# Whole-half squares, row sums out of the group-sum copy, and four gate copies

## The diff under test

A square is taken over a whole half of an image for one channel (1568 numbers) instead of over 784, so 4 instead of 8 for each image. The row sums come out of the same instruction that copies the group sums to SBUF, one for each half, and `keep_sums` is gone; `group_sums` and `row_sums` have two buffers. GpSimd's gate copies lie in four buffers; before, the first eight used one, and the later ones the space of W1. The lists of PE, DVE, POOL and SP have the same order as before; ScalarE's is the same but for the squares' counts, for the tasks that are gone, and for a few neighbours. The scratch space for dynamic DMA is set to 4096 bytes.

```diff
-PARTS = 8
+PARTS = 4
+COPY_BUFFERS = 4
 ...
-        group_sums = sb("group_sums", [P, QUARTER])
+        group_sums = sb("group_sums", [P, 2, QUARTER])
-        gate_copy = sb("gate_copy", [P, PIECE])
+        gate_copy = sb("gate_copy", [P, COPY_BUFFERS, PIECE])
 ...
-                    if b == 0 and n:
-                        pe.wait_ge(sums_kept, n)
+                    if n:
+                        pe.wait_ge(rows_summed, 2 * (n - 1) + b + 1)
 ...
-            def sum_rows(n, h=1):
+            def sum_rows(n, h):
                 act.wait_ge(sums_made, 2 * n + h + 1)
-                if n:
-                    act.wait_ge(means_made, n)
-                    act.wait_ge(*last_unread)
-                last_unread[:] = rows_summed, rows_until(n, h)
-                if n < EARLY:
-                    sc.activation(unread.rearrange("p (b n) -> p b n", b=2), sums_ps[:, :, 0:PIECE],
-                                  ACT.Copy, accum_out=row_sums[:, 0:1]).then_inc(rows_summed, 1)
-                else:
-                    sc.activation(unread[:, 0:PIECE], sums_ps[:, h, 0:PIECE],
-                                  ACT.Copy, accum_out=row_sums[:, h:h + 1]).then_inc(rows_summed, 1)
+                if n >= 2:
+                    act.wait_ge(pixels_made, n - 1)
+                sc.activation(group_sums[:, n % 2, h * PIECE:(h + 1) * PIECE], sums_ps[:, h, 0:PIECE],
+                              ACT.Copy, accum_out=row_sums[n % 2][:, h:h + 1]).then_inc(rows_summed, 1)
 ...
-            def keep_sums(n):
-                if n:
-                    act.wait_ge(pixels_made, n)
-                sc.copy(group_sums[:].rearrange("p (b n) -> p b n", b=2),
-                        sums_ps[:, :, 0:PIECE]).then_inc(sums_kept, 1)
 ...
-                    h, t2, s = j // 4, j % 4 // 2, j % 2
+                    h, t2 = j // 2, j % 2
-                    lo = h * CUT + s * CUT // 2
-                    sc.activation(unread, xs[:, n % SLOTS, t2, lo:lo + CUT // 2], ACT.Square,
+                    sc.activation(unread, xs[:, n % SLOTS, t2, h * CUT:(h + 1) * CUT], ACT.Square,
                                   bias=minus_shift[n % 2], accum_out=squares[n % 2][:, j:j + 1]).then_inc(squared, 1)
 ...
-                copy, in_weights, used = copy_of(pair, i)
-                if in_weights:
-                    act.wait_ge(parts_made, pairs)
-                if used:
-                    act.wait_ge(pool_added, used)
+                _, pooled = adds_before(pair, i)
+                if pooled >= COPY_BUFFERS:
+                    act.wait_ge(pool_added, pooled - COPY_BUFFERS + 1)
 ...
-    nc = bacc.Bacc("TRN2", target_bir_lowering=False, num_devices=1)
+    nc = bacc.Bacc("TRN2", target_bir_lowering=False, num_devices=1, dynamic_dma_scratch_size=4096)
```

ScalarE's list for images 5 and 6, where R is `sum_rows`, U `keep_means`, C `keep_sums`, Q `square` (image, first, end), V `variance_of`, K `keep_pixels`:

```diff
-                 (Z, 1), (V, 4), (D, 1, 0), (U0, 5), (Q, 5, 0, 1), (R, 5, 1), (D, 1, 1), (Q, 5, 1, 2), (C, 5),
-                 (K, 4), (Q, 5, 2, 3), (U, 5), (Q, 5, 3, 8), (R, 6, 0), (V, 5), (U0, 6), (Q, 6, 0, 3), (K, 5),
+                 (R, 5, 0), (Z, 1), (V, 4), (D, 1, 0), (U0, 5), (Q, 5, 0, 1), (R, 5, 1), (D, 1, 1), (K, 4),
+                 (Q, 5, 1, 2), (U, 5), (Q, 5, 2, 4), (R, 6, 0), (V, 5), (U0, 6), (Q, 6, 0, 2), (K, 5),
```

More of the change, by code:

```diff
@@ L29 @@
 BITS, STEPS = 3, 10
-PARTS = 8
+PARTS = 4
 SPREADS = 3
-SMALL = 4 + 2 + QUARTERS + PARTS + 2 + 2 * ROWS + 1 + 2 * (PARTS + 4)
-ADDS = 2 * PIECES
+SMALL = 6 + 2 + QUARTERS + PARTS + 2 + 2 * ROWS + 1 + 2 * (PARTS + 4)
+BATCHES = ((0, 1), (2, 3), (4, 5), (6, 7))
+FIRST_ADD = tuple(sum(len(batch) for batch in BATCHES[:b]) * PIECES for b in range(len(BATCHES) + 1))
+BATCH_OF = {n: (b, a) for b, batch in enumerate(BATCHES) for a, n in enumerate(batch)}
+COPY_BUFFERS = 4
 EARLY = 2
@@ L76, in gate_kernel @@
     images = x.shape[0]
-    pairs = images // 2
     x_v = x.rearrange("n (p t) h w -> n p t (h w)", p=P)
@@ L118, in columns @@
             return small[:, taken - n:taken]
-        row_sums, below, value = columns(2), columns(1).bitcast(F16)[:, 0:1], columns(1)
+        row_sums = [columns(2) for _ in range(2)]
+        below, value = columns(1).bitcast(F16)[:, 0:1], columns(1)
         candidate = value.bitcast(I32)
@@ L173, in gate_kernel @@
         rows_summed = sem("rows_summed")
-        sums_kept = sem("sums_kept")
         pilots_made = sem("pilots_made")
@@ L217, in adds_before, with pair_of_add, stores_of @@
             pooled = sum(len(on_pool[p]) for p in range(pair)) + sum(j in on_pool[pair] for j in range(i))
[L218 to L242, removed]
+            return FIRST_ADD[pair] + i - pooled, pooled
+        def pair_of_add(j):
+            pair = sum(first <= j for first in FIRST_ADD[1:])
+            return pair, j - FIRST_ADD[pair]
+        def stores_of(n, h):
+            ends = STORE_ENDS[n]
+            return sum(first // (PIECES // 2) == h for first in (0,) + ends[:-1])
         block = ctx.enter_context(nc.Block())
@@ L251, in load, with store @@
                 sp.dma_start(xs[:, n % SLOTS, :, cols], x_v[n, :, :, cols]).then_inc(loaded[n % SLOTS][h], 16)
-            def store(pair, a, first, last):
+            def store(n, first, last):
+                pair, a = BATCH_OF[n]
                 by_vector, pooled = adds_before(pair, a * PIECES + last)
@@ L257, in store @@
                     sp.wait_ge(pool_added, pooled)
-                n = pair * 2 + a
                 cols = slice(first * PIECE, last * PIECE)
@@ L281, in load_w2, with until_loaded @@
                     sp.dma_start(w2_sb[:, 0, half], w2[half]).then_inc(w2_in[2 * half], 16)
-            L, LA, S, W1, WE, W2 = load, load_anew, store, load_w1, load_w2_ends, load_w2
+            def until_loaded(n, h):
+                sp.wait_ge(loaded[n % SLOTS][h], 16 * (n // SLOTS + 1))
+            L, LA, S, W1, WE, W2, WL = load, load_anew, store, load_w1, load_w2_ends, load_w2, until_loaded
             for task, *args in [(L, 0, 0), (L, 0, 1), (L, 1, 0), (L, 1, 1), (W1,), (WE,), (W2, 0, 0),
[L285 to L294, removed]
+                               (W2, 0, 1), (W2, 1, 1), (W2, 1, 0), (L, 2, 0), (L, 2, 1), (L, 3, 0), (L, 3, 1),
+                               (L, 4, 0), (L, 4, 1), (L, 5, 0), (L, 5, 1), (S, 0, 0, 2), (S, 0, 2, 4),
+                               (S, 0, 4, 6), (S, 0, 6, 8), (LA, 6, 0), (LA, 6, 1), (S, 1, 0, 2), (S, 1, 2, 4),
+                               (S, 1, 4, 6), (S, 1, 6, 8), (LA, 7, 0), (LA, 7, 1), (S, 2, 0, 2), (S, 2, 2, 4),
+                               (S, 2, 4, 6), (S, 2, 6, 8), (S, 3, 0, 4), (S, 3, 4, 8), (S, 4, 0, 1),
+                               (S, 4, 1, 4), (S, 4, 4, 8), (S, 5, 0, 4), (S, 5, 4, 8), (S, 6, 0, 1),
+                               (S, 6, 1, 2), (S, 6, 2, 4), (S, 6, 4, 6), (S, 6, 6, 8), (S, 7, 0, 2),
+                               (S, 7, 2, 4), (S, 7, 4, 6), (S, 7, 6, 7), (S, 7, 7, 8)]:
                 task(*args)
@@ L298, in _ @@
                 for h in range(2):
-                    stores = sum(stores_of(n // 2, n % 2, h) for n in range(slot, images, SLOTS))
+                    stores = sum(stores_of(n, h) for n in range(slot, images, SLOTS))
                     sp.wait_ge(stored[slot][h], 16 * stores)
@@ L342, in pilot @@
             def pilot(n):
-                pe.wait_ge(rows_summed, rows_until(n, 0))
+                pe.wait_ge(rows_summed, 2 * n + 1)
                 take_bank(pilots_kept, n - EARLY + 1)
-                t.matmul(mean_ps, row_to_channels, row_sums[:, 0:1], start=True, stop=True)
-                every_quarter(mean8_ps, row_to_rows, row_sums[:, 0:1]).then_inc(pilots_made, 1)
+                t.matmul(mean_ps, row_to_channels, row_sums[n % 2][:, 0:1], start=True, stop=True)
+                every_quarter(mean8_ps, row_to_rows, row_sums[n % 2][:, 0:1]).then_inc(pilots_made, 1)
             def means(n):
-                pe.wait_ge(rows_summed, rows_until(n, 1))
+                pe.wait_ge(rows_summed, 2 * n + 2)
                 take_bank(means_kept, n + 1)
                 if n < EARLY:
-                    t.matmul(mean_ps, row_to_channels, row_sums[:, 0:1], start=True, stop=True)
-                    every_quarter(mean8_ps, row_to_rows, row_sums[:, 0:1]).then_inc(means_made, 1)
-                    return
+                    for h in range(2):
+                        t.matmul(mean_ps, row_to_channels, row_sums[n % 2][:, h:h + 1], start=h == 0, stop=h == 1)
                 for q in range(QUARTERS):
                     for h in range(2):
-                        last = t.matmul(mean8_ps[32 * q:32 * q + 32], row_to_rows, row_sums[:, h:h + 1],
+                        last = t.matmul(mean8_ps[32 * q:32 * q + 32], row_to_rows, row_sums[n % 2][:, h:h + 1],
                                         start=h == 0, stop=h == 1)
@@ L389, in first_layer @@
                     busy_net.append(pair)
-                    pe.wait_ge(pixels_kept, pair * 2 + 2)
+                    pe.wait_ge(pixels_kept, BATCHES[pair][-1] + 1)
                     if pair == 0:
@@ L470, in spread_piece @@
```

(80 more changed lines are left out.)

52 lines of the change are left out of this document (10 added, 42 removed).

## What the kernel has to compute

```python
xn = group_norm(x, 32 groups, eps=1e-5)              # per image and group: mean and variance over 8 x 3136
y = mean(xn, over the 256 channels).reshape(b, 3136)
y = relu(y @ W1.T)                                   # 196 hidden units
y = sigmoid(y @ W2.T)                                # one gate for each pixel
y[the 1568 smallest of each image] = 0               # half of the pixels
return x + y.reshape(b, 1, 56, 56)                   # the same gate for every channel
```

## Baseline

| | |
|---|---|
| time, median of 3 | 202.2 us |
| profiled execution's own time | 203.39 us |
| its span, slowest core (core 5) | 201.6 us |
| spans of the other cores | 194.6 to 197.8 us |
| granted TensorE clock of core 5 | 0.809 |
| TensorE matmuls busy | 147.8 us (73%) |
| VectorE busy | 120.0 us (60%) |
| ScalarE busy | 88.7 us (44%) |
| GpSimd busy | 55.8 us (28%) |
| ScalarE's squares (L589) | 48 x 951 ns |
| chain that ended last, by engine | PE 36%, DMA 22%, DVE 15%, SP's queue 9%, ACT 7%, POOL 4% |

### One profiled run, no edit

One profiled execution on the slowest core, in us unless ns is written; L12 is line 12 of the kernel. 1 busy time (PEld: TensorE's weight loads), 2 busy tenths in 40 slices (PEclk: granted clock), 3 DMA queues, 4 the chain that ended last, 5 costly groups with the idle time before them and its releaser, 6 DMA issues.

```text
span 201.6 us, 3362 instructions; the slowest of 8 cores (194.6 to 201.6 us)
## 1 busy us (share of the span) xinstructions
PE 147.8 (73%) x1251; PEld 62.3 (31%) x1251; DVE 120.0 (60%) x328; ACT 88.7 (44%) x225; POOL 55.8 (28%) x58
## 2 busy tenths in 40 slices
PE   0399899977776899999998999989999501127300
PEld 0133445512221352653535352343543100001000
DVE  0077972002752677942665856995758899889600
ACT  2003030003684898798898866688102620003200
POOL 0000101002100224202202025950206999008920
PEclk9999999696997875999699589987959955555555
DMA  6999999999999999967999999999102784707996
GB/s 149 305 307 324 364 317 250 158 355 338 324 331 334 328 329 347 408 218 179 272 394 297 226 338 356 382 357 353 58 0 106 309 367 178 314 5 278 365 386 248
DMA packets 13177, 56.72 MB, mean 281 GB/s; under 512 B 852, under 2 KB 2388, under 8 KB 13028
## 3 DMA queue, kind: packets, MB, share of 16 engines
q1 hardware_dynamic: 12872, 56.30, 83.5%
q10 hardware_dynamic: 288, 0.19, 0.4%
HBM read 30.80 MB, written 25.69 MB: 280 GB/s over the span
## 4 chain that ended last, share of the span: by engine, by line
PE 36%; DMA 22%; DVE 15%; SPq 9%; ACT 7%; POOL 4%; issue 2%; POOLq 1%; ACTq 0%; DVEq 0%
DMA xs<-x 22%; PE sums_ps L331 7%; PE net_bank L489 6%; PE net_bank L408 6%; SPq L251 5%; ACT marks L589 5%; PE spread_ps L475 5%; PE net_bank L441 5%; DVE marks L788 4%; PE stat_bank L381 4%; DVE small L790 4%; POOL xs L711 4%; DVE xs L748 3%; SPq L281 1%; DVE small L799 1%
## 5 line engine op out<-in xcount | busy, mean ns | idle before, releaser
L489 PE MATMUL net_bank<-count_consts 128*128 128x512 f16 x145 | 44.5, 434 | 9.2 <-DMA count_consts<-count_table 8.6
L589 ACT ACTIVATE marks<-xs,small 128x784 uint8<-128x784 f32 x48 | 45.6, 951 | 1.3
L748 DVE TENSOR_TENSOR xs<-xs,spread_ps 128x784 f32<-128x784 f32 x42 | 38.6, 966 | 9.8 <-PE spread_ps L475 9.7
L788 DVE TENSOR_SCALAR_CACHE_REDUCE marks<-gates,small 128x392 uint8<-128x392 f32 x40 | 24.8, 621 | 24.3 <-ACT gates L626 23.0
L331 PE MATMUL sums_ps<-xs,consts 128*32 128x392 f32 x256 | 29.7, 560 | 5.1 <-DMA xs<-x 5.1
L711 POOL TENSOR_TENSOR xs<-xs,w_sb 128x784 f32<-128x784 f32 x14 | 25.5, 1847 | 11.1 <-ACT w_sb L647 11.1
L475 PE MATMUL spread_ps<-masks,count_consts 128*128 128x392 bf16 x64 | 21.5, 409 | 7.3 <-DVE xs L748 3.8
L759 DVE BATCH_NORM_STATS2 masks<-xs 128x6 f32<-128x392 f32 x32 | 15.4, 554 | 13.8 <-DMA xs<-x 13.8
L711 POOL TENSOR_TENSOR xs<-xs,gate_copy 128x784 f32<-128x784 f32 x8 | 14.9, 1864 | 27.5 <-ACT gate_copy L647 27.5
L489 PEld LDWEIGHTS net_bank<-count_consts 128*128 128x128 f16 x145 | 13.6, 110 | 26.5 <-issue 9.4
L647 ACT COPY w_sb<-spread_ps 128x392 f32<-128x392 f32 x14 | 6.4, 491 | 28.6 <-PE spread_ps L475 28.6
(11 more groups left out here) (67 smaller groups left out, 138.2 us busy)
## 6 DMA issues: line engine op xcount, KB each, us to landing
xs<-x SPq DMA_DIRECT2D x16, 1568.0 KB, 28.2
out<-xs SPq DMA_DIRECT2D x18, 784.0 KB, 8.9
out<-xs SPq DMA_DIRECT2D x5, 1568.0 KB, 6.1
w_sb<-w SPq DMA_DIRECT2D x1, 2352.0 KB, 30.5
out<-xs SPq DMA_DIRECT2D x5, 392.0 KB, 3.6
w_sb<-w SPq DMA_DIRECT2D x2, 784.0 KB, 36.1
out<-xs SPq DMA_DIRECT2D x1, 1176.0 KB, 6.5
w_sb<-w_rest SPq DMA_DIRECT2D x2, 392.0 KB, 36.4
```

The costliest lines, as they stand in the source:

```text
L489: t.matmul(bank[:, :], before, before.unsqueeze(1).to_broadcast([P, 4, P]), start=True, stop=True)
L589: sc.activation(unread, xs[:, n % SLOTS, t2, lo:lo + CUT // 2], ACT.Square, bias=minus_shift[n % 2], accum_out=squares[n % 2][:, j:j + 1]) ...
L748: v.tensor_tensor(values, values, gate, ALU.add).then_inc(added, 1)
L788: v.tensor_scalar(ties, gates[:], value, None, ALU.is_lt, ALU.add, accum_out=below).then_inc(counted, 1)
```

## On the chip

The kernel now needs 1.0% less time.

The changed kernel takes 202.1 us (median of 20 runs, 199.32 to 204.05), the kernel before 202.93 us in the same series (20 runs, 201.99 to 204.46). The ratio is 0.990, with a 95% interval of 0.9866 to 0.9935: faster by about 2.0 us of 202.93. The ratio leaves disturbed runs out; over all 20 runs the means are 203.06 and 201.89 us, 1.2 us apart, so the gain lies between 1.2 and 2.0 us.

What follows compares the result with a forecast made beforehand. Fixed lists bound the kernel, one engine after another at the end of the waits, with ScalarE on the chain for 7%. Gains of 0.7 and 0.4 to 0.6 us sum to about 1.2, so 201.0 us, between 199.2 and 202.8.

Steps and rivals of the forecast that it cites:

- the two places that should bring the gain: Copy of the group sums at 73 us, about 0.7 us; image 5's last squares at 101 to 107 us, 0.4 to 0.6 us.
- a third that I ruled out: From 110 us on, including the third search: lists of TensorE, VectorE and GpSimd set the pace unchanged, so no gain counted.
- ScalarE's saving lies mostly beside the chain: Whole kernel: squares give back some 7 us and later group-sum copies 5 us more on ScalarE, nearly all beside the chain.
- My size for a square: ScalarE's squares: 0.95 us for 784 numbers, starting 1.08 us apart; 1.85 us estimated for 1568, some 7 us over 24 pairs.
- The second search, 0.4 to 0.6 us: At 101 to 107 us: image 5's last five squares and a row sum end late; VectorE waits 0.78 us, usually 0.21.
- The copy of the group sums at 73 us, 0.7 us: At 73 us it holds up the pixel means' copy, their matmuls from 73.93 and VectorE's first-pair adds: about 0.7 us.
- From 110 us on the lists set the pace, as before: From 110 us: TensorE's list, then VectorE's search and GpSimd's adds set the pace, their lists unchanged; no gain counted.
- The four copy buffers free no wait on the chain: GpSimd's gate copies: four buffers gain nothing on the chain, since ScalarE waited 0.2 us for GpSimd in all.
- The one by GpSimd's second split: Last pair: GpSimd's second split starts only after copies waiting for its own adds; with the longer squares' delays, 203.5 us.
- The other, longer squares that hold up what stands behind them: On ScalarE: longer squares delay row sums and gate copies by up to 0.8 us each; with the split's delay, 203.5 us.

## Review

### Why the prediction was right on the time, and where its steps missed

I forecast 201.0 us from 202.2, a gain of 1.2 us (0.6%), within 199.2 to 202.8. Measured were 202.1 us against 202.93 in the same series by the medians, and a ratio of 0.990 (0.9866 to 0.9935): a gain of 1.2 to 2.0 us. The size and the sign were right. Of the two places that should bring the gain, one did and one did not, and a third that I ruled out did. That the sum came out near is in part luck: the 0.7 us that did not come was made up by some 0.5 us that I had not counted.

**The main cause.** ScalarE's squares end sooner ahead of the variance and the pixel sums that stand in TensorE's list between the rounds of VectorE's searches. In the second and third search TensorE waited 0.60 us for squares and 0.33 us for the coefficients behind them (mean of 8 cores, both searches together); in the changed kernel, and with the longer squares alone, it did not wait for either. With the longer squares alone the kernel had a ratio of 0.9934 (0.9892 to 0.9976) and a mean span over the cores of 194.98 us against 196.68, 1.70 us less. The rounds of the searches account for about 1.0 us of that (0.35 and 0.14 us in the second search, and 0.5 us in the third on the cores at full clock); where the rest comes from isn't shown. The search of the second pair took 21.00 us instead of 22.04. Its eighth round, whose total stands right behind image 5's variance, took 1.38 us instead of 1.73. With the row sums merged alone it stayed at 1.80, with the four gate copies alone at 1.84, and in the whole change it is 1.39.

**ScalarE's saving lies mostly beside the chain: right.** It lost 14.7 us of busy time for 1.2 to 2.0 us of the kernel's. With three quarters of the squares' work left out it lost 22.4 us more, and the ratio fell only from 0.990 to 0.9834. What limits the gain there is in part the loads of x: from the first mask to the third TensorE waited for them 0.31 us before, 1.15 us with the change and 2.68 us with the short squares (mean of 8 cores, one execution each), up to 2.95 us at once. My size for a square was off: I estimated 1.85 us for 1568 numbers, it took 1.60 and neighbours start 1.73 us apart (the median), so two squares of 784, at 1.08 us each, give back 0.43 us and not 0.31.

**The second search, 0.4 to 0.6 us: right in place and size.** It fell by 0.68 us (22.04 to 21.36, mean of 8 cores). By the medians the eighth round has 0.34 us less and the tenth, behind image 5's pixel sums, 0.14 us less: 0.48 us in place of the 0.4 to 0.6. The rest lies in rounds that also move with the clock, and isn't assigned.

**The copy of the group sums at 73 us, 0.7 us: missed.** I took the copy that the chain ran through for what held TensorE up, on one core, and its whole length for the gain. The wait that it could end is shorter, on TensorE's timeline of the kernel before, core 5:

```profile
73.93 0.39 PE L359 MATMUL stat_bank<-small,consts 128*32 128x1 f32 x14 [0.40 <-ACT pixels L606]
```

That is 0.40 us on this core and 0.08 us on the mean of the eight. The copy was gone, the copy of the pixel means behind it came 0.7 us sooner after the mask (1.27 instead of 1.97 us, mean of the cores), and VectorE's first add came at 2.05 us after the mask instead of 2.11: nothing. TensorE's list has the pixel sums of image 2 and three spreads ahead of that point, and those waited as long as before for the coefficients of image 2, 1.00 us on the mean where it had been 0.89. Core 5, the one I had read, was the only one of the eight where this wait had been nothing (0.01 us). Two things keep this wait. ScalarE reads the variance behind the first square of image 3, and this square is now 1.60 us long: counted from the end of the mask, TensorE's variance came 0.27 us sooner than before, and ScalarE read it 0.11 us later (means of the cores). The coarser pieces took back at this one place what the squares ahead of it had given. And GpSimd's steps on the coefficients fall into VectorE's masking, as they did before on seven cores. On GpSimd's timeline of the changed kernel, core 0:

```profile
68.28 0.77 POOL L657 TENSOR_SCALAR small<-small 128x1 f32<-128x1 f32 x1 [16.17 <-ACT small L571]
69.13 1.32 POOL L660 TENSOR_TENSOR small<-small,consts 128x1 f32<-128x1 f32 x1
```

and VectorE's on the same core:

```profile
68.34 0.62 DVE L785 SCALAR_TENSOR_TENSOR masks<-gates,small,masks 128x392 f32<-128x392 f32 x1
...
69.06 1.03 DVE L793 TENSOR_TENSOR_SCAN ranks<-marks,small 128x392 int16<-128x392 uint8 x1
```

The two steps take 0.30 and 0.56 us when VectorE isn't masking (140.03 and 140.41 us on core 0 of the kernel with four gate copies alone). With squares of a quarter of the length the coefficients came in time and the wait was 0.00 us on every core. Reading the variance ahead of that square wasn't tried on the chip, so how much it would free by itself is open.

**"From 110 us on the lists set the pace, as before": missed, and this put the third search at nothing.** The third pair's search fell by 0.48 us on the mean, and among the cores that had the full clock all through it the shortest went from 23.7 to 23.1 us. TensorE's list has image 7's variance and pixel sums in this search as it has image 5's in the second, and on five of eight cores it waited 0.47 to 0.48 us there for the squares; with the change it doesn't. The shortest is 23.1 us with the squares alone, 23.4 with the row sums alone and 23.7 with the gate copies alone. I had read only core 5 from there on, one of the three without this wait.

**"The four copy buffers free no wait on the chain": right, but they aren't free of effect.** Alone they have a ratio of 0.9974 (0.9929 to 1.0019). (The 0.2 us that I gave for ScalarE's wait for GpSimd is that of its gate copies; its splits waited 1.6 us more.) The fourth search fell by 0.17 us with the whole change and 0.18 us with them alone, since GpSimd pauses 1.11 us in it. I had named two ways in which the time could end on the other side. The one by GpSimd's second split was right in its mechanism, the split does start later, and wrong in its sign. The other, longer squares that hold up what stands behind them, shows on a small scale: the fifth round of the third search took 2.21 us instead of 1.99 with the change and 2.22 with the longer squares alone, and the other two parts alone left it at 1.98 and 1.99. What holds it up there wasn't traced.

**What stays open.** The three parts alone take 1.70, 0.66 and 0.27 us off the mean span, 2.6 us in all. Each of them includes the smaller scratch space for dynamic DMA, whose own effect no run shows. The whole change has not been run on the same chip with them, so whether they add up isn't shown; its ratio of 0.990 lies above the product of theirs, 0.986. The longer waits for x would fit that: 1.15 us with the whole change, and 0.21, 0.57 and 0.30 us with the squares, the row sums and the gate copies alone.

### What to carry to other kernels

When engines work through fixed lists, ask of each saving which task of which list waits for it last, and check that on all cores: an engine that is on the chain for 7% of the span can give 15 us and return 1.2 to 2. A step in the chain is not yet a wait that its removal ends: look at how long the engine behind it really waits there, and at what else stands ahead of it in the same list. Time that is freed ahead of a load can come back as a wait for that load. Longer instructions save their fixed cost, but each small urgent task behind one now waits for the whole of it, so putting the urgent task first is worth a trial (none was made here).

### What the runs showed of the hardware that I had not expected

A one-column operation of VectorE with both inputs in SBUF takes 0.15 us alone and 0.93 us while GpSimd adds two SBUF tensors (128 x 784, 1.83 us each), in rounds of the fourth search that such an add overlaps; it ends 0.02 us behind the add (157.38 + 1.83 = 159.21 us, and 158.30 + 0.93 = 159.23). Once it took 1.62 us. The other way round, a one-column power on GpSimd took 1.32 us instead of 0.56 while VectorE ran its scan (1.03 us, 69.06 to 70.09 us). (The Trainium skill, *SBUF — State Buffer*, section *Who interferes with whom*: a VectorE instruction with two SBUF inputs contends with a GpSimd instruction that reads SBUF; the ports that they share are an exclusive lock, and the order of issue decides which of the two blocks. The two traces agree.) So a pause of 1.11 us on GpSimd, seemingly a loss, made VectorE's search 0.18 us shorter: its fourth round by 1.36 us, against 0.72 and 0.47 us that the fifth and the eighth lost under the adds that came later.

The granted clock goes with most of the spread between cores in one stretch: over 48 cores of six executions the time from the first mask to the second pair's gates correlates with it at -0.92, and goes from 18.7 us at 1.00 to 25.5 us at 0.73. On core 0 of the changed kernel it fell to its lower level (1.2 of 2.4 GHz) 0.7 us after the 1.65 us in which TensorE waited for GpSimd, and 14 small matmuls then took 2.66 us instead of 1.64. On core 5, after the same wait of 1.65 us, they took 1.64. Over the 48 cores the clock of this stretch correlates with the length of that wait at -0.43, and the kernel with short squares, where the wait is nothing, has the highest mean, 0.93. So a wait may cost more than its length, but these runs show that only as a tendency.
